# Cross attention: the weighted sum three slots back moved ahead of a slot's projection jobs

## The edit

In the layers that are not causal (the two cross-attentions) `weigh` of the tile three slots back is called ahead of the loop over the slot's projection jobs instead of behind it. Causal layers keep their order. The number of instructions and all waits stay as they are.

```diff
                         if L.causal and qt == QT - 1 and n:
                             weigh(n - 1, it, QT - 1)
+                        bn, bq = behind(n, qt, LAG)
+                        weighing = bn >= 0 and not (L.causal and bq == QT - 1)
+                        if weighing and not L.causal:
+                            weigh(bn, it, bq)
                         for x, (kind, half) in enumerate(L.jobs(n, qt)):
                             job(n, it, qt, x, kind, half)
-                        bn, bq = behind(n, qt, LAG)
-                        if bn >= 0 and not (L.causal and bq == QT - 1):
+                        if weighing and L.causal:
                             weigh(bn, it, bq)
```

## The computation

```python
q = rmsnorm((x @ Wq).reshape(B, Sq, H, D), gq)
k = rmsnorm((ctx @ Wk).reshape(B, Skv, H, D), gk)
v = (ctx @ Wv).reshape(B, Skv, H, D)
attn = softmax(einsum('bqhd,bkhd->bhqk', q, k) / sqrt(D), axis=-1)
out = einsum('bhqk,bkhd->bqhd', attn, v).reshape(B, Sq, H * D) @ Wo
```

## Where the time went without the edit

| what | before |
|---|---|
| median of 3 runs | 2567.34 us (2564.31 to 2570.44) |
| the profiled execution: its time, its span | 2569.18 us, 2567.2 us |
| TensorE busy over the span | 2404.7 us (94%) |
| VectorE busy | 1838.0 us (72%) |
| ScalarE busy | 1590.1 us (62%) |
| GpSimd busy | 886.2 us (35%) |
| mean granted TensorE clock | 0.977 of full speed |

### One profiled run, no edit

The page is one execution under the profiler, slowest core; times in us unless marked ns, Lnnn a source line. Parts: engine busy times, 40 slices in busy tenths (PEclk is TensorE's granted clock), DMA queues, the critical chain, the costliest instruction groups (busy, mean ns, idle before and its releaser), DMA issues. The chain is left out here.

```text
span 2567.2 us, 57966 instructions
## 1 busy us (share of the span) xinstructions
PE 2404.7 (94%) x21584; PEld 1559.9 (61%) x21584; DVE 1838.0 (72%) x3355; ACT 1590.1 (62%) x2734; POOL 886.2 (35%) x816
## 2 busy tenths in 40 slices
PE   7999998989999999999998999999899999999974
PEld 4655555546776667765464666665466666665432
DVE  5777777757777777785665666666578888885497
ACT  5677776258888888884244565653277777774244
POOL 6666666634433444344232222225100000013111
PEclk9999999999999999999998999999999999999987
DMA  3433334426666666676331443454188777777400
GB/s 99 89 76 88 76 88 111 124 45 117 120 122 120 118 115 121 118 124 142 143 127 41 88 97 94 97 98 132 25 145 149 146 149 146 148 145 151 99 9 25
DMA packets 770310, 273.85 MB, mean 107 GB/s; under 512 B 738016, under 2 KB 740832, under 8 KB 768736
## 3 DMA queue, kind: packets, MB, share of 16 engines
q1 hardware_dynamic: 768384, 265.82, 50.1%
q0 software_dynamic: 1760, 5.77, 0.8%
HBM read 84.55 MB, written 6.44 MB: 35 GB/s over the span
## 5 line engine op out<-in xcount | busy, mean ns | idle before, releaser
L924 ACT ACTIVATE phl<-p,ri 128x1024 bf16<-128x1024 f32 (+4 forms) x512 | 437.4, 854 | 381.7 <-DVE ri L1249 352.6
L1259 DVE SCALAR_TENSOR_TENSOR phl<-p,ri,phl 128x1024 bf16<-128x1024 f32 (+4 forms) x512 | 512.8, 1001 | 144.6 <-issue 122.3
L937 ACT ACTIVATE p<-p,nb 128x1024 f32<-128x1024 f32 (+4 forms) x512 | 435.8, 851 | 51.7 <-DVE nb L1242 37.2
L1328 PE MATMUL ps<-wo_lo,v_hi 128*128 128x128 bf16 x2496 | 440.8, 220 | 0.3 <-issue 0.3
L1327 PE MATMUL ps<-wo_hi,v_hi 128*128 128x128 bf16 x2240 | 396.5, 220 | 24.5 <-DMA wo_hi<-phl 15.9
L1329 PE MATMUL ps<-wo_hi,v_lo 128*128 128x128 bf16 x2240 | 396.3, 219 | 0.0
L1327 PE MATMUL ps<-k_hi,q_hi 128*128 128x512 bf16 (+3 forms) x768 | 272.4, 355 | 20.9 <-DVE nb L1240 18.7
L1328 PE MATMUL ps<-k_lo,q_hi 128*128 128x512 bf16 (+3 forms) x768 | 271.9, 354 | 0.0
L1329 PE MATMUL ps<-k_hi,q_lo 128*128 128x512 bf16 (+3 forms) x768 | 271.9, 354 | 0.0
L557 POOL TENSOR_SCALAR wkv_hi<-raw_kv 128x1024 bf16<-128x1024 f32 (+1 forms) x56 | 49.6, 886 | 643.4 <-PE ps L1329 529.0
L1328 PEld LDWEIGHTS ps<-wo_lo,v_hi 128*128 128x128 bf16 x2496 | 245.3, 98 | 33.4 <-issue 0.4
(11 more groups left out here) (216 smaller groups left out, 6130.3 us busy)
## 6 DMA issues: line engine op xcount, KB each, us to landing
raw_kv<-in_wkvself SPq DMA_DIRECT2D x32, 512.0 KB
raw_q<-in_wqself SPq DMA_DIRECT2D x32, 256.0 KB
raw_q<-in_woself SPq DMA_DIRECT2D x32, 256.0 KB
raw_q<-in_wqcross SPq DMA_DIRECT2D x32, 256.0 KB
raw_q<-in_wocross SPq DMA_DIRECT2D x32, 256.0 KB
wo_hi<-phl SPq DMA_TRANSPOSE x384
wo_lo<-phl SPq DMA_TRANSPOSE x384
raw_kv<-in_wkvcross SPq DMA_DIRECT2D x24, 256.0 KB
```

The costliest lines, as they stand in the source:

```text
L924: nc.scalar.activation(m["ph"](qt, w), m["p"][:, qt % 2, 0:w], ACT.Copy, scale=ri[:, qt % 2:qt % 2 + 1]).then_inc(p_norm, 1)
L937: nc.scalar.activation(prob, prob, ACT.Exp, scale=1.0 if L.rms else -1.0, bias=nb[:, qt % 2:qt % 2 + 1], accum_out=rs[:, qt % 2:qt % 2 + 1 ...
L1259: nc.vector.scalar_tensor_tensor(out=m["pl"](qt, w), in0=m["p"][:, qt % 2, 0:w], scalar=ri[:, qt % 2:qt % 2 + 1], in1=m["ph"](qt, w), op0= ...
L1328: nc.tensor.matmul(o, l(0), r(1), start=False, stop=False)
```

## Forecast, written ahead of the run

The prediction took TensorE to set the pace in the cross-attentions, with hardly any idle time. From 2567 us it added 24 us for the second cross-attention and 2 us for the first, giving 2593 us, range 2570 to 2615 us.

## Measured

Change in run time: +0.87%.

The kernel became slower: 2588.77 us (median of 4 runs, 2585.22 to 2592.66) against 2565.82 us for the kernel before beside it (2564.29 to 2570.44). The ratio is 1.0087, with a 95% interval of 1.0074 to 1.0100; the medians lie 23 us apart.

The account below looks back on a forecast made before the run.

Parts of the forecast that it names:

- TensorE sets the pace and nothing is to be gained: Both cross-attentions: TensorE busy 200.0 and 199.4 us of two 200 us stretches, so the change can gain almost nothing.
- The tightest place is slot 0 of the odd units of the second cross-attention: There the weighted sum came 3.7 us after its transpose's issue; without the 1.3 us K half in front, 2.4 us.
- A landing of 3.5 to 4.5 us after the issue, a wait of 1.1 to 2.1 us, and about 1.6 us lost in each of 15 units: Second cross-attention, slot 0 of odd units: TensorE newly waits for the low part's transpose, 24 us in all.
- A later Q job of the even units, which makes VectorE issue the transpose about 0.5 us later: Second cross-attention: Q ends 1.5 us later, right ahead of the next scores; VectorE issues the transpose about 0.5 us later.
- The first cross-attention costs 0 to 10 us, put at 2 in the sum: First cross-attention: longer slots, some 5 us or more from issue to use, so a loss of 0 to 10 us.
- The way to the other side, a landing in 2.5 us after which nothing waits: Transposes usually land in about 2.5 us, 4.5 us was a crowded queue: about 2565 us; faster by over 0.2%: 0.03.

## Afterwards

### Why the prediction was right, and where a term was off

Main cause. In the cross-attentions TensorE had no idle time to win, and the projection job that stood between the scores and the weighted sum was what covered the flight of a DMA transpose. With the weighted sum moved ahead of it, TensorE reaches the sum before the turned probabilities have landed, waits, and then does the job that it could have done meanwhile. In the second cross-attention TensorE's waits for that transpose rose from 6.4 to 26.2 us, and the stage from 497.1 to 515.1 us; moving the call in slot 0 of the 15 odd units alone, ahead of a K half of 1.3 us, already took the kernel from 2567.6 to 2580.2 us and the stage from 497.1 to 512.9 us. There the low part of the probabilities lands 3.2 us after its issue, and TensorE, without the K half, would be ready for it after about 2.4 us.

Point by point:

- *TensorE sets the pace and nothing is to be gained.* Right: in the kernel before, two stretches of 200 us had it busy 200.0 and 199.4 us at granted clock 1.00, and no version with the sum moved anywhere was faster.
- *The tightest place is slot 0 of the odd units of the second cross-attention.* Right. The move there alone costs 15.8 us in the stage, the move everywhere else 6.4 us; by the medians of the whole kernel 12.6 and 8.1 us, and of the 8.1 us about 2.4 us are the first cross-attention's.
- *A landing of 3.5 to 4.5 us after the issue, a wait of 1.1 to 2.1 us, and about 1.6 us lost in each of 15 units.* The mechanism was right and the term mis-sized. The landing was taken from the one wait read in the kernel before (4.5 us), which was an unusual one: at that same place the kernel after shows 4.9 us, against 3.3 to 3.4 us in the regular pairs. An odd and an even unit together took 31.53 us before (the same weighted sum started at 1987.99 and, two pairs on, at 2051.05) and 32.56 us after (2022.87 to 2055.43), so 1.03 us was lost each time. With 3.4 us from issue to landing this puts TensorE's arrival about 2.4 us after the issue, as forecast. Fifteen times 1.03 us is 15.5 us; the irregular places at the stage's start and end bring it to 18.0 us.
- *A later Q job of the even units, which makes VectorE issue the transpose about 0.5 us later.* The cost was about half that, and most of it not by that path. With the Q job left ahead of the weighted sum in the even units, a pair took 0.26 us less (32.30 against 32.56 us) and the stage 511.0 instead of 515.1 us. The issue itself moved by only 0.12 us, from 3.27 to 3.39 us after the scores' last weight load; the rest is a landing after 3.36 instead of 3.18 us. The 1.6 us of the forecast is the middle of the wait alone, so this 0.5 us was named but not added to it.
- *The first cross-attention costs 0 to 10 us, put at 2 in the sum.* Right in range: 3.6 to 6.4 us in four profiles, and 2.4 us by the medians when changed alone (ratio 1.0011, 1.0002 to 1.0021). It took 633.8 us for the 128 slots that the second does in 497.1 us, and its transposes mostly land in time. Its longest wait is at the end, after the last jobs.
- *The way to the other side, a landing in 2.5 us after which nothing waits.* It fell: in this place the regular landings that TensorE waited for took 3.1 to 3.4 us. That the 4.5 us was out of the ordinary was right.

The total of 2593 us was 4 us above the measured 2588.8 us. The sum was 24 us for the second cross-attention and 2 us for the first; the profiles show 18.0 and 5.7 us. The first term was too large by its landing, the second too small, and part of the error cancelled: that the total came so near is partly luck.

For the landing, the Trainium skill has an estimate to set beside the trace. Its page "DMA: Bandwidth & Descriptors" gives about 2.0 us of fixed cost per DMA (section "Anatomy of one DMA — SWDGE (gpsimd) path") and an effective 261 GB/s for a DMA transpose with a non-contiguous middle dimension, measured on one kernel (section "Latency and other measured facts"). For 128 x 1024 values of bf16, 262 KB, an estimate by those two figures is 2.0 + 1.0 = 3.0 us. The kernel after shows this for the low part's transposes between 1900 and 2300 us (count and median us from issue to landing):

```profile
wo_lo<-phl SPq DMA_TRANSPOSE x98, 3.2
```

At the critical place it is 3.4 us. So they agree within some tenths, though the fixed cost is stated there for another issuing path and no run here splits the time into its parts.

### What to carry to other kernels

Ahead of reordering a saturated engine, list for each wait that doesn't show the time from the producer's issue to the consumer's arrival, and set it beside the transfer's usual flight time. A wait of zero in the profile says nothing of its margin: here it was some 0.4 us (3.7 us from issue to use before the change, about 3.3 us for a landing in the kernels where it was waited for). Independent work that stands in front of a consumer may be what hides a transfer; in this kernel it was worth most in the stage with the shorter slots. Take the flight time from several regular instances; the one transfer that was waited for can be among the slowest, as here, and not the typical one.

### What the runs showed that was not expected

The irregular landing comes back at one place. The transposes issued near 1920 us were on the chain for 4.93 us in the kernel after and 4.89 us in the kernel with only slot 0 moved, and the one in the kernel before released TensorE after 4.5 us, while the regular ones took 3.1 to 3.4 us. Here they are in the kernel with only slot 0 moved, the long one and the next three:

```profile
1919.80 4.89 DMA wo_lo<-phl
...
1955.50 3.09 DMA wo_lo<-phl
...
1987.75 3.23 DMA wo_lo<-phl
...
2020.13 3.25 DMA wo_lo<-phl
```

The DMA view of the kernel after, from 1918 to 1926 us, shows what else was moving around the long landing (the first line has GB/s in steps of 0.2 us):

```profile
GB/s 146 17 0 0 0 0 0 0 0 60 220 223 212 200 196 168 176 197 206 134 40 0 0 8 9 10 9 142 289 308 273 271 64 9 146 289 273 288 270 265
...
q8 instruction: 1, 0.02, 1.0%
q14 instruction: 1, 0.01, 0.2%
```

From 1922.2 to 1923.4 us, with the transposes in flight, the DMA engines moved next to nothing, and one packet of each instruction queue (q8 and q14) went through in these 8 us. The six profiles agree on this. Of the 24 landings of over 4 us that TensorE waited for in the second cross-attention, 22 had a packet of an instruction queue between issue and landing; of the 25 shorter ones outside the stretch from 1980 to 2290 us, two had one. Inside that stretch none of the six shows such a packet, and no landing that was waited for there took over 3.8 us. So the long landings go with the transfers of the instruction queues at the stage's start and end. That these cause them is not shown, as no run changed them.
